# Two routed stages run back to back with both preparations ahead of them, weight low parts on GpSimd, stages written out

## The edit

The preparation of layer 2's second half is no longer woven into `moe(2,0)`: all engines run it before. Then come `moe(2,0)` and `moe(2,1)` in a row, then `prep(3,0)`, beside which layer 3's weights are prepared, then `prep(3,1)`, then both stages of layer 3. The loop form of the stages is gone on TensorE, ScalarE and VectorE: all iterations are written out. The low parts of layer 3's weights are a subtraction on GpSimd, for which ScalarE also scales the source in place. `scatter(2,1)` is interleaved with `back(2,0)` as `scatter(3,1)` was with `back(3,0)`, with ten sends ahead in place of four. In `dense(1,1)` from unit `PLACED` on VectorE multiplies by the gate and adds to x itself (four operations per unit), and GpSimd leaves the stage there and does the sends alone. The rows of a layer's first half are brought back at the start of its second wide stage.

```diff
-EARLY = 4
+EARLY = 10
...
+        def direct(l, h, u):
+            return (l, h) == (1, 1) and u >= PLACED
...
-                if (l, h) == (NL - 1, 1):
+                if h > 0:
                     bring(l, 0)
...
                     moe(l, h)
-                    if (l, h) != (NL - 1, 0):
-                        bring(l, h)
+                bring(l, 1)
...
+            def low_weights():
+                for k in range(PIECES):
+                    pool.wait_ge(s["w_hi"], SPARSE + PIECES + k + 1)
+                    if k < 4:
+                        hi, lo = ((gA, gB), (uA, uB))[k // 2]
+                        at = slice(k % 2 * UPW, (k % 2 + 1) * UPW)
+                        pool.tensor_tensor(lo[:, at], stage[k % 2][:, 0:UPW], hi[:, at], ALU.subtract).then_inc(s["w_lo"], 1)
...
+                    if direct(l, h, u):
+                        return
                     pool.wait_ge(s["gated"], ub + u + 1)
...
-                    if u >= begin:
-                        next(aside, None)
-                        next(aside, None)
...
-            back(2, 0, iter(()), 0)
-            for _ in scatter(2, 1):
-                pass
+            back(2, 0, scatter(2, 1), EARLY)
             back(2, 1, iter(()), 0)
+            low_weights()
...
-                    a.activation(dst, src, ACT.Copy, scale=WSCALE).then_inc(s["w_hi"], 1)
+                    ins = a.activation(dst, src, ACT.Copy, scale=WSCALE)
+                    if l > SPARSE:
+                        ins = a.activation(src, src, ACT.Copy, scale=WSCALE)
+                    ins.then_inc(s["w_hi"], 1)
...
-                if aside is None:
-                    middle(a, body)
-                else:
-                    for i in range(1, LOOPS - 1):
-                        body(i)
+                for i in range(1, LOOPS - 1):
+                    body(i)
...
-            moe(2, 0, Woven(after(2, 0)))
-            Woven(prep(3, 0)).upto(LAST)
-            moe(2, 1, None)
+            Woven(prep(2, 1)).upto(LAST)
+            for h in range(HALVES):
+                moe(2, h, None)
             a.wait_ge(s["y_done"], tile_base(3, 0))
-            beside(Woven(prep(3, 1)), Woven(wprep(3)))
+            beside(Woven(prep(3, 0)), Woven(wprep(3)))
+            Woven(prep(3, 1)).upto(LAST)
...
+                    if direct(l, h, u):
+                        v.wait_ge(s["added"], ub + u)
+                        for t_ in range(SPAN):
+                            xt = x[h][:, s8 * SPAN + t_, :]
+                            ins = v.scalar_tensor_tensor(xt, PB[3 + (ub + u) % 3][:, t_ * C:(t_ + 1) * C],
+                                                         gd[h][:, s8 * SPAN + t_, e:e + 1], xt, ALU.mult, ALU.add)
+                        ins.then_inc(s["added"], 1)
+                        return
...
```

More of the change, by code:

```diff
@@ L397, in weave @@
             return [todo[min(len(todo), -(-(v + 1) * len(todo) // used)) - 1] for v in range(n)]
+        PLACED = weave(1, 1).index(next(k for k in weave(1, 1) if k >= ROUTE + 20)) // 2 + 4
+        def direct(l, h, u):
+            return (l, h) == (1, 1) and u >= PLACED
         def tile_base(l, h):
@@ L424, in experts @@
             return {k: eng.snap((w >> (3 * (k + 1))) & (E - 1), min_val=0, max_val=E - 1) for k in tiles}
-        def middle(eng, body):
-            with eng.Fori(1, LOOPS - 1) as i:
-                body(i)
         def split_base(l, h):
@@ L600, in scatter @@
                         yield
+            def low_weights():
[5 more added lines that the diff above has]
+                        pool.tensor_tensor(lo[:, at], stage[k % 2][:, 0:UPW], hi[:, at], ALU.subtract).then_inc(s["w_lo"], 1)
+                    else:
+                        src = stage[0][0:CH, 0:E * NSP * C].rearrange("p (k c) -> p k c", c=C)
+                        pool.tensor_tensor(dV[:, :, 1, :], src, dV[:, :, 0, :], ALU.subtract).then_inc(s["w_lo"], 1)
             def back(l, h, aside, early):
@@ L616, in back, with dense @@
                     pass
-            def dense(l, h, aside, begin):
+            def dense(l, h):
                 ub = unit_base(l, h)
@@ L626, in dense @@
                     pool.tensor_tensor(xv, xv, tg[u % 2], ALU.add).then_inc(s["added"], 1)
-                    if u >= begin:
-                        next(aside, None)
-                        next(aside, None)
-            placed = weave(1, 1).index(next(k for k in weave(1, 1) if k >= ROUTE + 20)) // 2 + 4
             first = scatter(SPARSE, 0)
@@ L634, in _ @@
                 for h in range(HALVES):
-                    dense(l, h, first, placed if (l, h) == (1, 1) else NUNIT)
+                    dense(l, h)
             for _ in first:
                 pass
-            back(2, 0, iter(()), 0)
-            for _ in scatter(2, 1):
-                pass
+            back(2, 0, scatter(2, 1), EARLY)
             back(2, 1, iter(()), 0)
+            low_weights()
             for _ in scatter(3, 0):
@@ L1276, in moe @@
                 body23(0, first=True)
[L1277 to L1281, removed]
+                for i in range(1, LOOPS - 1):
+                    body23(i)
                 body23(LOOPS - 1)
@@ L1365, in _ @@
                     dense(l, h, Woven(after(l, h)))
[L1366 to L1369, removed]
+            Woven(prep(2, 1)).upto(LAST)
+            for h in range(HALVES):
+                moe(2, h, None)
+            for h in range(HALVES):
+                Woven(prep(3, h)).upto(LAST)
             moe(3, 0, None)
@@ L1587, in down @@
                     if c == 0:
-                        wait_from(pe, s["gated"], ub + u - 2)
+                        wait_from(pe, s["added" if u >= 3 and direct(l, h, u - 3) else "gated"], ub + u - 2)
                         row = b2p[:, (l * E + e) * C:(l * E + e + 1) * C].unsqueeze(1).broadcast_to([2, SPAN, C])
@@ L1679, in moe @@
                 if (l, h) == (SPARSE, 0):
-                    pe.wait_ge(s["gated"], unit_base(SPARSE, 0))
+                    pe.wait_ge(s["added"], unit_base(SPARSE, 0))
                 turn_rows(0, 0, 0)
```

## What the kernel has to compute

```python
x = x + _L2_conv_ref(_ln_c(x), w1, w2, w_enc, b_enc)   # a gate per image and channel from four pooled bands
t = _to_tokens(x)
t = t + _L2_ffn_ref(_ln_t(t), router_w, w1, w2, w3)
...
x = x + _L3_conv_ref(_ln_c(x), weight, bias)           # depthwise 3 x 3 convolution
t = t + _L3_ffn_ref(_ln_t(t), router_w, w1, w2, w3)

def _L2_ffn_ref(x, router_w, w1, w2, w3):              # _L3_ffn_ref is the same
    logits = flat @ router_w.T
    topk_probs, topk_idx = top_k(softmax(logits), 2)
    topk_probs = topk_probs / (sum(topk_probs) + 1e-09)
    h = silu(einsum('nc,ehc->neh', flat, w1)) * einsum('nc,ehc->neh', flat, w3)
    y = einsum('neh,ech->nec', h, w2)
    return einsum('ne,nec->nc', gates, y)
```

## The kernel as it stood

| | value |
|---|---|
| median of three runs | 2269.54 us |
| profiled execution, its own time | 2262.46 us |
| its span in the profile | 2260.6 us |
| TensorE busy | 1582.5 us (70%) |
| VectorE busy | 1702.9 us (75%) |
| ScalarE busy | 1361.3 us (60%) |
| GpSimd busy | 998.4 us (44%) |
| mean granted clock of TensorE | 0.822 |

### One profiled run, no edit

The page is one execution under the profiler, slowest core; times in us unless marked ns, Lnnn a source line. Parts: engine busy times, 40 slices in busy tenths (PEclk is TensorE's granted clock), DMA queues, the critical chain, the costliest instruction groups (busy, mean ns, idle before and its releaser), DMA issues.

```text
span 2260.6 us, 51407 instructions
## 1 busy us (share of the span) xinstructions
PE 1582.5 (70%) x16820; PEld 1182.9 (52%) x16821; DVE 1702.9 (75%) x2874; ACT 1361.3 (60%) x2473; POOL 998.4 (44%) x955
## 2 busy tenths in 40 slices
PE   4467777778677667766776933699923599958994
PEld 3334434435343334335776832588822488847884
DVE  3567777876877668646788977788887788849886
ACT  0256665686779676876565840377741377747774
POOL 1024334432223212783232567344478477754443
PEclk8578768787887677998887975699965699979997
DMA  7000000000001100000000110010021111120002
GB/s 309 0 26 1 1 26 1 1 1 1 1 1 68 58 1 1 18 21 23 16 20 16 31 58 22 22 28 27 24 106 46 26 37 37 34 66 25 27 28 90
DMA packets 53032, 76.29 MB, mean 34 GB/s; under 512 B 14905, under 2 KB 37642, under 8 KB 50206
## 3 DMA queue, kind: packets, MB, share of 16 engines
q1 hardware_dynamic: 30658, 43.26, 6.1%
q0 software_dynamic: 22208, 30.81, 3.9%
HBM read 40.89 MB, written 35.19 MB: 34 GB/s over the span
## 4 chain that ended last, share of the span: by engine, by line
PE 24%; DVE 16%; POOL 10%; issue 8%; ACT 2%; DMA 1%; POOLq 0%; SPq 0%; DVEq 0%; ACTq 0%
PE bank L1640 8%; PE bank L1641 7%; POOL rows L588 5%; PE bank L1654 4%; POOL y L612 3%; DVE tmp L1089 2%; PE bank L1656 2%; DVE hl L1254 2%; PE bank L1394 1%; POOL x L626 1%; DVE act L1250 1%; PE bank L1536 1%; PE bank L1626 1%; DVE st L913 1%; DVE tmp L1066 1%
## 5 line engine op out<-in xcount | busy, mean ns | idle before, releaser
L612 POOL DMA_INDIRECT y<-ysb,ids x352 | 396.2, 1126 | 474.2 <-DVE ysb L1240 402.3
L626 POOL TENSOR_TENSOR x<-x,ysb 128x256 f32<-128x256 f32 x288 | 267.8, 930 | 658.6 <-DVE ysb L1328 650.0
L778 ACT ACTIVATE hb<-bank,bias_sb 128x512 f32<-128x512 f32 x432 | 299.5, 693 | 238.6 <-issue 137.4
L588 POOL DMA_INDIRECT rows<-rowsb,pos x288 | 322.4, 1120 | 98.5 <-issue 74.8
L1250 DVE TENSOR_TENSOR act<-bank,act 114x512 f32<-114x512 f32 x352 | 241.2, 686 | 132.8 <-ACT act L796 85.3
L796 ACT ACTIVATE act<-bank 114x512 f32<-114x512 f32 x352 | 210.2, 597 | 185.0 <-PE bank L1641 181.8
L1640 PE MATMUL bank<-xT,gA 128*114 128x256 f16 x1056 | 298.6, 307 | 18.2 <-issue 9.4
L1640 PE MATMUL bank<-xT,uA 128*114 128x256 f16 x1056 | 272.3, 282 | 28.0 <-DVE act L1250 21.6
L1641 PE MATMUL bank<-xT,gB 128*114 128x256 f16 x1056 | 279.9, 282 | 0.0
L1641 PE MATMUL bank<-xT,uB 128*114 128x256 f16 x1056 | 273.8, 283 | 0.0
L1654 PE MATMUL bank<-dW,hl 114*128 x2112 | 260.7, 224 | 6.3 <-DVE hl L1254 5.2
(11 more groups left out here) (246 smaller groups left out, 3390.5 us busy)
## 6 DMA issues: line engine op xcount, KB each, us to landing
xs<-rows SPq DMA_DIRECT2D x176, 65.0 KB
stage<-up SPq DMA_DIRECT2D x8, 1368.0 KB, 8.2
rows<-land POOLq DMA_DIRECT2D x8, 1137.5 KB, 17.7
y<-ysb,ids POOLq DMA_INDIRECT x352
rows<-rowsb,pos POOLq DMA_INDIRECT x288
stage<-down SPq DMA_DIRECT2D x2, 1368.0 KB
rowsb<-y SPq DMA_DIRECT2D x4, 640.0 KB, 6.4
rows<-land POOLq DMA_DIRECT2D x4, 585.0 KB, 20.4
```

The lines of the kernel that those rows point to most:

```text
L588: pool.indirect_dma_start(rows_d[l - SPARSE][h], bass.IndirectOffsetOnAxis(pos[h][:, k, j:j + 1], 0), words(h)[:, j * RW // 2:(j + 1) * RW ...
L612: pool.indirect_dma_start(y_d[h], bass.IndirectOffsetOnAxis(ids[h][:, t * SUB + u:t * SUB + u + 1], 0), ysb[t % UNROLL][:, u * C:(u + 1) * ...
L626: pool.tensor_tensor(xv, xv, tg[u % 2], ALU.add).then_inc(s["added"], 1)
L778: ins = a.activation(dst[:, 0:SPAN * P], PB[w % 3][:, :], ACT.Gelu, scale=1.0 / WSCALE, bias=b1T[l][:, at:at + 1])
```

## Expected

It took layers 2 and 3 to be bound by the work standing between or inside their wide stages. Terms -65 -8 -20 +85 -29 -22 gave about -59, or 2210 us, range 2178 to 2238.

## On the chip

Change in run time: -2.9%.

The changed kernel takes 2205.07 us (median of four runs, 2196.85 to 2208.97) against 2270.07 us before: ratio 0.9711, 95% interval 0.9677 to 0.9746, about 65 us less. Its profiled execution took 2207.45 us, with a span of 2205.6 us; the spans of the two profiled executions differ by 55 us.

A forecast was written before the change was run, and what follows sets the result against it.

The forecast's parts named there:

- The narrow stage: Last narrow stage: without GpSimd's additions ScalarE sets the pace, about 100 us in place of 122, -22 us.
- The exposed preparation: Preparation of layer 2's second half, now ahead of its wide stages: 85 us added, where layer 3's exposed one took 122.
- The first stages of both pairs: First wide stages of layers 2 and 3: GpSimd's sends pace them, about 223 us to the second's start, -65 and -8.
- The second stages: Second wide stages of layers 2 and 3: about 10 us gained each from being written out, -20 us.
- The preparations of layer 3: Second preparation loses the rows' return and VectorE's weight low parts, -26 us; ScalarE's double conversions in the first, -3 there.

## Afterwards

### Why the prediction was right, and where it was not

The time, forecast at 2210 us and measured at 2205.07, and the direction were right. The main cause of the measured gain is two parts of the change: with GpSimd's additions put back into the last narrow stage the kernel took 2238.48 us, 33 us more; with TensorE's iterations looped again it took 2242.01 us, 37 us more. The kernel before with these two parts alone (and ten early sends) took 2210.93 us against 2266.61 us, 56 of about 62 us (2266.61 - 2205.07). The two numbers add up to more for two reasons. The run with loops had all four wide stages as loops, the kernel before only three. And in the old order the shorter narrow stage is paid back in part: TensorE's first wide tile then waits 8.60 us for GpSimd's last row sends, in place of 1.25. The new order gained 4 us on top of that (each of its four runs is below each of the four without it, the nearest by 0.1 us), the low parts on GpSimd 2 us, which is within the spread of the runs.

Point by point, where a minus is time saved:

- The narrow stage was forecast at -22 us, a stretch of 100 us by ScalarE's busy time. The mechanism was right and the size too small: the stretch took 92 us in place of 122. GpSimd's two sends and an addition took 3.32 us per unit; with VectorE adding in place a unit took 2.31 us. ScalarE was busy for 89.61 of 92 us, and the part is worth 33 us when it is undone alone.
- The exposed preparation was forecast at 85 us and took 82.
- The first stages of both pairs were forecast at 223 us, paced by GpSimd's sends. They took 197 + 18 and 195 + 19 us to the start of the next stage. GpSimd did pace them: in layer 2's it had, from its first send on, no idle time but about 0.30 us ahead of each instruction, and TensorE stood for 18 us while it finished. The size was off by 8 and 9 us, because the pace came from a stage that ran as a loop: there GpSimd's instructions took 1.09 us each, in the written-out stage 1.02. Why they did is open.
- The second stages were forecast at -20 us together and gave 5.5 + 7.5.
- The preparations of layer 3 failed: forecast were -26 us in the second of them, since the return of rows and VectorE's weight low parts leave it, and -3 in the first, -29 together; measured were -21.8 (136.0 to 114.2 us) and +8.0 (128.8 to 136.8 us), -13.8 together. The step that failed took the subtractions on GpSimd for free. They stopped VectorE: three of its operations took 10.47, 5.82 and 5.95 us where the same ones otherwise take 0.17, 0.83 and 1.22, 20.0 us in all, on the path. Against that stands the wait for returning rows, which had cost the first preparation 11.69 us and went. In the second, that wait had been only 4.20 us, because VectorE's first two subtractions ran inside it; with these low parts (15.36 us) and a wait of 2.55 us ahead of them it makes the 22 us that went, not 26. The Trainium skill, SBUF — State Buffer, "Who interferes with whom", has VectorE and GpSimd share one pair of SBUF ports: an operation of VectorE in the mode that needs this pair too, or with two SBUF inputs, can contend with GpSimd, and for that mode it says that whoever issues first has the pair for the whole instruction and the other blocks. The trace agrees: the 10.47 us end with the second of two GpSimd operations of 5.4 us each. Putting the low parts back on VectorE won nothing (2206.66 us), because its own subtractions and the waits ahead of them cost 21.8 us.
- So the sum of -59 us against -62 to -65 measured is partly luck: the preparations of layer 3 came out 15 us worse than forecast and the second stages 7 us worse, the first stages 17 us better and the narrow stretch 8 us better (by its length; 11 by the run that undoes it).

The written-out iterations pay through TensorE alone. With loops on ScalarE and VectorE but not on TensorE the kernel took 2206.26 us, no more than with none. TensorE stops for 0.94 to 1.06 us at each turn against about 0.4 us in the written-out form, the turn makes an iteration 1.06 us longer, and 36 turns cost 37 us. What TensorE does in that time the trace does not show, nor where the part of the 1.06 us lies that the longer stop does not cover. The Trainium skill, Runtime: NRT & Kernel Launch, "Instruction fetch mechanics", says that a taken branch out of the loaded window breaks the sequential prefetch of instructions and stalls the engine; the stop at the turn agrees with that in its place, and no run here tells the fetch from the rest of the turn.

### What to carry to other kernels

Before a stage is moved, look for the engine that never waits in it: where GpSimd both issues sends and adds, taking away either one can be worth more than a new order of the stages (33 us against 4 here). An order that puts other work over the sends still has its use: it keeps the time won from coming back as a wait of the next stage. Where a loop of the engines is tight on TensorE, measure the stop at its turn, multiply by the turns, and write out TensorE's instructions first; the other engines' loops can stay if they have slack. Work handed to GpSimd beside VectorE is not free even when GpSimd is idle: check in the trace whether VectorE's small operations grow while it runs.

### What the hardware showed that was not expected

An operation of VectorE on 128x16 stood for two of GpSimd's operations in a row, 10.47 us, and did not get in between them.

GpSimd's indirect sends do not take a fixed time. In the GpSimd-paced first stage of layer 2 most took 0.95 to 1.0 us, 30 of 160 over 1.15 us; with the iterations of the stages looped again GpSimd's instructions took 1.09 us each in place of 1.02, and the stage with its gap grew from 215 to 225 us, although GpSimd's own program was the same and it had no idle time beyond issue. The longer sends overlapped VectorE's subtraction of the low part, which has two SBUF inputs, by more (0.65 us on average against 0.32 for the short ones in the changed kernel). They also overlapped its multiplications, which read one input from PSUM, by more (0.68 against 0.51), and a longer send overlaps more of anything. That the overlap with the subtraction makes them longer is not shown; no run separated it.
